# Graph block kernel: end sums on the vector engine, gathers and splits in another order, node table later

**Profiler page.** The page is one execution under the profiler, slowest core; times in us unless marked ns, Lnnn a source line. Parts: engine busy times, 40 slices in busy tenths (PEclk is TensorE's granted clock), DMA queues, the critical chain, the costliest instruction groups (busy, mean ns, idle before and its releaser), DMA issues.

```text
span 425.3 us, 5394 instructions
## 1 busy us (share of the span) xinstructions
PE 387.2 (91%) x1945; PEld 332.5 (78%) x1945; DVE 252.4 (59%) x721; ACT 145.1 (34%) x312; POOL 127.0 (30%) x165
## 2 busy tenths in 40 slices
PE   4999996999999999999998999999979999978390
PEld 3778895999888998988887989878969898755280
DVE  7858658333586234784672348746722487567745
ACT  3512411131215243422244543314354433154442
POOL 6101030010024610043749000457480002582025
PEclk9999999999999999999999999999999999999755
DMA  7200000300002300603424004343330021430113
GB/s 221 33 2 0 2 0 1 100 1 2 0 2 99 99 2 0 198 1 78 97 101 123 0 26 119 106 104 86 107 100 2 25 50 75 103 47 2 49 49 99
DMA packets 26943, 24.54 MB, mean 58 GB/s; under 512 B 2978, under 2 KB 20260, under 8 KB 26916
## 3 DMA queue, kind: packets, MB, share of 16 engines
q1 hardware_dynamic: 23348, 17.90, 13.8%
q0 software_dynamic: 2752, 6.29, 7.1%
q10 hardware_dynamic: 816, 0.00, 0.1%
HBM read 15.28 MB, written 8.91 MB: 57 GB/s over the span
## 4 chain that ended last, share of the span: by engine, by line
PE 61%; DVE 20%; POOL 9%; issue 4%; ACT 3%; DMA 2%; SPq 0%; DVEq 0%; POOLq 0%; ACTq 0%
PE yps L700 19%; PE left L768 14%; PE left L790 12%; PE att L700 7%; POOL rstd L399 3%; DVE tv L1222 3%; PE att L756 2%; DVE smg L1284 2%; POOL r L428 1%; PE att L797 1%; DMA x_rows<-y 1%; DVE y L1257 1%; POOL tv L417 1%; DVE tv L1216 1%; POOL tv L411 1%
## 5 line engine op out<-in xcount | busy, mean ns | idle before, releaser
L700 PE MATMUL yps<-rh,kth 128*128 128x384 f32 x192 | 65.9, 343 | 0.0
L700 PE MATMUL yps<-rl,kth 128*128 128x384 f32 x192 | 64.7, 337 | 0.0
L700 PE MATMUL yps<-rh,ktl 128*128 128x384 f32 x192 | 64.7, 337 | 0.0
L1188 DVE TENSOR_TENSOR y2l<-yps,y2h 128x256 fp32r<-128x256 f32 x32 | 13.5, 422 | 58.5 <-ACT y L551 58.4
L1180 DVE TENSOR_TENSOR ktl<-left,kth 128x512 fp32r<-128x512 f32 x32 | 22.0, 688 | 39.6 <-ACT kth L528 39.5
L469 POOL TENSOR_TENSOR avl<-tv,avh 128x512 fp32r<-128x512 f32 x6 | 8.8, 1473 | 106.9 <-ACT avh L571 106.9
L550 ACT ACTIVATE y2h<-yps 128x256 fp32r<-128x256 f32 x32 | 12.3, 384 | 77.7 <-PE yps L700 77.5
L700 PEld LDWEIGHTS yps<-rh,kth 128*128 128x128 f32 x192 | 36.5, 190 | 0.6 <-issue 0.2
L700 PEld LDWEIGHTS yps<-rl,kth 128*128 128x128 f32 x192 | 36.5, 190 | 0.4
L700 PEld LDWEIGHTS yps<-rh,ktl 128*128 128x128 f32 x192 | 36.4, 190 | 0.0
L528 ACT ACTIVATE kth<-left 128x512 fp32r<-128x512 f32 x32 | 19.1, 596 | 44.5 <-PE left L768 44.2
(11 more groups left out here) (295 smaller groups left out, 948.4 us busy)
## 6 DMA issues: line engine op xcount, KB each, us to landing
xraw<-in_x_dram SPq DMA_DIRECT2D x16, 256.0 KB, 4.1
x_rows<-y SPq DMA_DIRECT2D x12, 256.0 KB, 2.0
r<-x_rows SPq DMA_DIRECT2D x3, 1024.0 KB, 8.0
out_dram<-r SPq DMA_DIRECT2D x12, 256.0 KB, 2.3
u_rows_d<-tv SPq DMA_DIRECT2D x6, 256.0 KB, 2.1
r<-in_adj_dram SPq DMA_DIRECT2D x4, 256.0 KB, 3.5
out_dram<-xraw SPq DMA_DIRECT2D x4, 256.0 KB, 2.3
r<-u_rows_d,small POOLq DMA_INDIRECT x12, 5.5
```

Of the source, the lines that this page charges most:

```text
L700: mm = pe.matmul(out_ap, l, r, start=(i == 0), stop=(i == len(todo) - 1))
L1188: dve.tensor_tensor(y2l[:, rows, cols], ps[:, :, 2 * D:3 * D], y2h[:, rows, cols].bitcast(F32), ALU.subtract)
```

**Old kernel.**

| what | value |
|---|---|
| median of three runs | 426.84 us (425.99 to 426.94) |
| profiled execution | 427.06 us, span 425.3 us |
| PE busy | 387.2 us (91% of the span) |
| DVE busy | 252.4 us (59%) |
| ACT busy | 145.1 us (34%) |
| POOL busy | 127.0 us (30%) |
| chain that ended last | PE 61%, DVE 20%, POOL 9%, issue 4%, ACT 3%, DMA 2% |
| mean granted PE clock | 0.969 of full speed |

**Task.**

```python
def gnn(x, adj, alpha, w, d, fc_w, fc_b):
    h = einsum('bnd,ed->bne', x, fc_w) + fc_b
    alph = sigmoid(alpha)[:, None]
    w_eff = w * clip(d, 0, 1) @ w.T
    for _ in range(8):
        ax = einsum('nm,bmd->bnd', adj, h)
        h = h + 0.125 * (alph * 0.5 * (ax - h) + h @ w_eff - h + x)
    return h

def attention(H, W_lin, W_val, a, W_out, A0, src, dst):
    Xq, Xv = H @ W_lin.T, H @ W_val.T            # as 4 heads of 32
    e = einsum('behd,hd->beh', leaky_relu(Xq[:, src] + Xq[:, dst], 0.2), a)
    e = e + log(A0[src, dst] + 1e-8)
    attn = softmax of e over the edges with the same src
    Y = segment_sum(attn * Xv[:, dst], src)
    return Y @ W_out.T

x = layernorm(x + gnn(x, adj, ...))
x = layernorm(x + attention(x, ..., adj, src, dst))
```

**Modification.** Four things change. The sums of the edge ends (`add_ends`) move from POOL to DVE, behind the split of the first batch's results. On POOL the gathers of the nodes (`gather_z`) go ahead of and between the roots of the first norm, and the splits of the first two batches of the next chunk's `x` stand at the end of each body, ahead of the `avl` subtractions. In the prologue the node table is built by two calls of `node_counts` and one of `node_rows` further down DVE's order, where the whole of it stood in `edge_onehots`; ACT takes the norm of the second tile earlier. In the tail `gather_z` comes behind the roots of the last first norm, DVE's statistics of the second norm of chunk 2 (`z_stats`, `moments`) stand behind the `avl` subtractions and between the `u_lo` subtractions, and all four ACT normalisations of that chunk stand behind the `u_hi` copies, where two stood ahead of them.

```diff
                             ap=ends_u[:, t, s:s + 1], axis=0)).then_inc(ends_landed[t], 16)

-            def add_ends(cc):
-                for t in range(ET):
-                    pool.wait_ge(ends_landed[t], 32 * (cc + 1))
-                    pool.tensor_tensor(both_rows(t), both_rows(t), dst_rows(t), ALU.add).then_inc(ends_added, 1)
-
-            def gather_z(cc):
+            def gather_z(cc, tiles):

                 if cc == 0:
...
                 pool.wait_ge(u_stored, 16 * ET * (cc + 1))
                 pool.sem_inc(z_turn, 1)
-                for t in range(NT):
+                for t in tiles:
                     pool.indirect_dma_start(r2[:, t, :], None, u_rows_d, bass.IndirectOffsetOnAxis(
                         ap=node_u[:, t:t + 1], axis=0), compute_op=ALU.add).then_inc(z_landed[t], 16)
...

                     pool.wait_ge(x_lo, 1)
-                pool.wait_ge(x_loaded, 16 * NT * (c + 1))
-                if attend:
-                    split_x(c, 0)
+                if head:
+                    pool.wait_ge(x_loaded, 16 * NT)
+                    split_x(c, 1)
+                else:
                     if c >= 2:
-                        gather_z(c - 2)
+                        gather_z(c - 2, range(NT - 1))
                     rsqrt(0, c - 1, 0, 2)
-                split_x(c, 1)
-                if attend:
+                    if c >= 2:
+                        gather_z(c - 2, range(NT - 1, NT))
                     rsqrt(0, c - 1, 2, 2)
                 split_x(c, 2)
...
                         pool.indirect_dma_start(a_edge[:, t:t + 1], None, adj_flat,
                                                 bass.IndirectOffsetOnAxis(ap=idx_u[:, t:t + 1], axis=0)).then_inc(adj_picked, 16)
-                if attend:
+                else:
                     gather_ends(c - 1)
                     if c >= 2:
                         rsqrt(1, c - 2, 0, 2)
                         rsqrt(1, c - 2, 2, 2)
-                    add_ends(c - 1)
                 split_x(c, 3)
+                if c + 1 < CHUNKS:
+                    pool.wait_ge(x_loaded, 16 * NT * (c + 2))
+                    split_x(c + 1, 0)
+                    split_x(c + 1, 1)
                 if attend:
                     for p in range(2):
...

             def tail(cc):
-                gather_z(cc - 1)
                 rsqrt(0, cc, 0, 1)
                 rsqrt(0, cc, 1, 1)
...
                 rsqrt(0, cc, 2, 1)
                 rsqrt(0, cc, 3, 1)
+                gather_z(cc - 1, range(NT))
                 rsqrt(1, cc - 1, 0, 2)
                 rsqrt(1, cc - 1, 2, 2)
...

             def lin(cc, p, q_bank, v_bank):
+                if p == 0:
+                    need(act, u_stored, 16 * ET * cc)
                 act.wait_ge(lin_ready, 4 * cc + 2 * p + 1)
                 act.activation(tt[:, 2 * p:2 * p + 2, :], q_bank[:, :].rearrange("p (b e) -> p b e", b=2),
...

                     normalise(0, c - 1, 0, x1)
+                    normalise(0, c - 1, 1, x1)
                     baby_hi(c, 0, 1)
-                    normalise(0, c - 1, 1, x1)
+                    normalise(0, c - 1, 2, x1)
                     baby_hi(c, 0, 2)
                     xt_copy(c, 1)
-                    normalise(0, c - 1, 2, x1)
                 baby_hi(c, 1, 1)
                 baby_hi(c, 1, 2)
...
                 lin(cc, 1, *left)
                 exponential(cc)
-                for t in range(PAIRS):
-                    normalise(1, cc - 1, t, r2)
                 for p in range(2):
                     av_copy(cc, p)
                 for t in range(ET):
                     u_hi(cc, t)
-                for t in range(PAIRS, NT):
+                for t in range(NT):
                     normalise(1, cc - 1, t, r2)
                 for t in range(PAIRS):
...
             def edge_onehots():

-                for t in range(NT):
-                    for op, total, marks in ((ALU.is_le, upto_f, sme), (ALU.is_equal, has_f, smf)):
-                        ins = dve.tensor_scalar(marks[:, :], rows_f[:, 0:E], iota_c[:, t:t + 1], 0.0, op, ALU.add, accum_out=total[:, t:t + 1])
-                    link(ins)
-                link(dve.tensor_scalar(has_f, has_f, 1.0, None, ALU.min))
-                link(dve.tensor_scalar(upto_f, upto_f, -1.0 - E, None, ALU.add))
-                link(dve.tensor_tensor(upto_f, upto_f, has_f, ALU.mult))
-                dve.tensor_scalar(node_u, upto_f, float(E), None, ALU.add).then_inc(nodes_ready, 1)
                 dve.wait_ge(zero_stored, 16)
                 link(dve.tensor_tensor(same[:, 1:E], rows_f[:, 1:E], rows_f[:, 0:E - 1], ALU.is_equal))
...
                     ins = dve.tensor_scalar(apad[rows, h:h + 1], ones[rows, 0:1], a_c[rows, :], None, ALU.mult)
                 link(ins)
+
+            def node_counts(tiles):
+
+                for t in tiles:
+                    for op, total, marks in ((ALU.is_le, upto_f, sme), (ALU.is_equal, has_f, smf)):
+                        ins = dve.tensor_scalar(marks[:, :], rows_f[:, 0:E], iota_c[:, t:t + 1], 0.0, op, ALU.add, accum_out=total[:, t:t + 1])
+                    link(ins)
+
+            def node_rows():
+
+                link(dve.tensor_scalar(has_f, has_f, 1.0, None, ALU.min))
+                link(dve.tensor_scalar(upto_f, upto_f, -1.0 - E, None, ALU.add))
+                link(dve.tensor_tensor(upto_f, upto_f, has_f, ALU.mult))
+                dve.tensor_scalar(node_u, upto_f, float(E), None, ALU.add).then_inc(nodes_ready, 1)
                 dve.sem_inc(tv_free, 1)

...
                     ins = dve.bn_stats(st[:, k, t, b, :], rows[:, b * D:(b + 1) * D])
                 ins.then_inc(ln_stats[k], 1)
+
+            def add_ends(cc):
+                for t in range(ET):
+                    dve.wait_ge(ends_landed[t], 32 * (cc + 1))
+                    dve.tensor_tensor(both_rows(t), both_rows(t), dst_rows(t), ALU.add).then_inc(ends_added, 1)

             def z_stats(cc, t):
...
                 if head:
                     edge_onehots()
+                else:
+                    add_ends(c - 1)
                 baby_lo(c, 2, 1)
                 if head:
...
                 if head:
                     u_copy(1)
+                    node_counts(range(PAIRS))
                 else:
                     leaky(c - 1, 1, att[0])
...
                         ins = dve.tensor_scalar(log_rep[:, t, :], ones[:, :], log_c[:, t:t + 1], None, ALU.mult)
                     ins.then_inc(log_rep_ready, 1)
+                    node_counts(range(PAIRS, NT))
+                    node_rows()
                 else:
                     softmax_sum(c - 1)
...
                 x1_split(cc, 2, y2h, y2l, x1_last)
                 x1_split(cc, 3, y2h, y2l, x1_last)
-                for t in range(PAIRS):
-                    z_stats(cc - 1, t)
-                moments(1, cc - 1, 0, 2)
                 for b in range(CB):
                     gather_lo(cc, b, yps[:, b, :], *((gh[:, b, :], gl[:, b, :]) if b < 2 else (kth[:, 0, b - 2, :], ktl[:, 0, b - 2, :])))
...
                     dve.tensor_tensor(avl[:, 2 * p:2 * p + 2, :], vv[:, 2 * p:2 * p + 2, :],
                                       avh[:, 2 * p:2 * p + 2, :].bitcast(F32), ALU.subtract).then_inc(av_lo, 1)
-                for t in range(PAIRS, NT):
-                    z_stats(cc - 1, t)
+                z_stats(cc - 1, 0)
+                z_stats(cc - 1, 1)
+                u_lo(cc, 0)
+                z_stats(cc - 1, 2)
+                moments(1, cc - 1, 0, 2)
+                u_lo(cc, 1)
+                z_stats(cc - 1, 3)
                 moments(1, cc - 1, 2, 2)
-                for t in range(ET):
-                    u_lo(cc, t)
                 dve.wait_ge(ln_shift[1], NT * cc)
                 for t in range(NT):
```

**Forecast.** The prediction took PE to bound all four chunks, with the end passing between engines only in the tail. Its terms, -7.5 + 1.9 - 1.3 + 3.1 = -3.8 us, gave 423.0 us, range 419.5 to 426.2.

**After the run.** The kernel now needs 0.9% less time.

The changed kernel took 423.14 us (median of five runs, 422.16 to 423.46), where the kernel before took 426.84 (five runs, 425.99 to 428.45): a ratio of 0.991, 95% interval 0.988 to 0.994. The profiled execution took 422.16 us with a span of 420.4, 4.9 us under the span of before.

The account below looks back on a forecast made before the run.

Parts of the forecast that it names:

- The prologue, 3.2 us for the node table: Prologue: PE's 3.2 us wait for DVE, held by one-hot work with the node table in it, was counted as removed.
- The edge ends, 4.3 us: Two chunks: PE's 4.3 us wait for POOL's sums of the edge ends, behind second-norm roots, was counted as removed.
- The splits ahead of the avl subtractions, +1.9 us in chunk 2: Chunk 2: splits delay the x loads, avl ends some 4 us later, PE's slack hides about half: +1.9 us.
- The start of the tail, -1.3 us: Tail: DVE takes up PE's last output tile without being held by a norm waiting for a root: -1.3 us.
- The end of the tail, +3.1 us: End of tail: POOL's final roots wait for four tiles of ACT's normalising where two took 3.17 us: +3.1 us.

**Why the prediction was right, and which of its terms were off.**

The prediction was 423.0 us against 423.14 measured. The main cause of the gain is the one it named: TensorE, the bounding engine, no longer waits for GpSimd's sums of the edge ends (4.3 us in the profile of the kernel before) and for VectorE's work behind the node table (3.2 us). With the table alone put back the kernel took 427.36 us, with the sums alone put back on GpSimd 428.27 us, against 427.90 for the kernel before in the same session; so either of the two parts alone, undone, takes back about the whole net gain. That the forecast is only 0.1 us off is luck in part: the terms below were off by up to 1.8 us, to both sides, and the median of the kernel before alone was 426.84 us in one session and 427.90 in the next.

- **The prologue, 3.2 us for the node table: right.** PE came to chunk 1 earlier by 3.1 us, and the table's new places cost nothing: in DVE's timeline the two halves lie at 86.1 to 87.9 and 93.5 to 96.2 us, where DVE was waiting for PE or had slack.
- **The edge ends, 4.3 us: the waits were right, and the term too small by 1.8 us for the profiled executions.** The step counted the idle time alone. In the profile of the kernel before, the longer wait, 2.6 us, was followed by about 3.4 us in which PE was granted half its clock, and the work behind it up to the scores took 21.7 us instead of 19.95. With only the sums put back on GpSimd, waits of 4.0 us and the stretch at 0.50 both returned. Term by term this part was worth 1.7 + 2.6 + 1.8 us, about 6.0, between the two profiles; between the timed runs it was 4.1 us. The clock's share differs from one execution to the next: with only the sums put back, the three executions with a mean granted clock of 0.971 took 426.2 to 426.6 us, the two with 0.958 and 0.959 took 430.0 and 430.6. The Trainium skill, in TensorE: Matmul & The Clock Gate, section What's actually happening, says that the clock is set by how busy PE has been recently; the trace agrees here, as the clock was 1.00 before the idle time and 0.50 right behind it, but idle time does not account for every stretch (last section).
- **The splits ahead of the avl subtractions, +1.9 us in chunk 2: this step failed in its mechanism.** It took x to land near 268.5 us on the clock of the kernel before; it had landed by 264.1 on that of the changed one, which runs 3.4 us ahead there, about 1 us sooner than assumed, and PE waited only 0.3 us for avl; chunk 2 lost 0.9 us in all, where the sum had 1.9. The larger loss, 1.6 us, came in chunk 1, for which the sum had nothing: there the splits ran on GpSimd just as DVE multiplied out the softmax, and three DVE instructions with both inputs in SBUF took 0.71, 1.49 and 0.71 us instead of 0.42. PE's attention waits for the last of them. With the splits put behind the avl subtractions all three took 0.42 us and the kernel 419.66 us, 0.981 of the kernel before instead of 0.991. The cost of this part was thus about 2.5 us by the trace and not 1.9, and moving it off was worth more than the sum had allowed.
- **The start of the tail, -1.3 us: right.** The root that DVE needed no longer stood behind the gathers, and the last output tile was taken up 1.3 us sooner relative to what went before. With the tail put back to its old order 1.2 us of it were lost again.
- **The end of the tail, +3.1 us: right that GpSimd's final roots now wait for ACT, and lucky in the size.** ACT's 6.26 us of normalising stand ahead of the final roots, and 3.2 us are lost. But the step took the two tiles of the kernel before (3.17 us) as what these roots waited for, and they waited for VectorE's moments: the two tiles were done 2.4 us before the roots began. And the four tiles begin 2.4 us later behind the start of PE's `u_tile` than the two did (8.3 instead of 5.9 us), because ACT first waits for GpSimd's root of that norm. The sum had neither, and the two cancel. With the tail put back to its old order the kernel took 420.27 us, 0.983 of the kernel before: as a whole the tail part made the kernel slower, by some 2.4 us in the trace.

Between the two profiled executions the terms add to -3.1 - 6.0 + 2.5 - 1.3 + 3.2 = -4.7 us, against 4.9 in the spans and -3.8 in the sum: two misses, 1.8 us too little for the ends and 0.6 too little for the splits, partly cancel. The medians differ by 3.7 us. The changed kernel's median is 1 us above its profiled execution, which had the highest mean granted clock of its five (0.971; the others had 0.965 to 0.969 and took 0.7 to 1.3 us longer). So more time below full clock goes with the longer times; where it lay is not shown. It may be chunk 1, as the kernels with the table, the sums or the tail put back each show a half-clock stretch there behind the wait that the splits cause, and the kernel with the splits moved off does not.

**What to carry to other kernels.**

Price a wait of the bounding engine by what follows it as well as by its length: when TensorE stands still for some microseconds in the middle of dense work, look at the granted clock behind the gap (behind one of 2.6 us here the same work took 1.8 us longer). And before work is moved on GpSimd to a time when it was idle, look at what VectorE does then: two-input instructions with both inputs in SBUF were held up until GpSimd's instruction ended (0.71 to 1.49 us instead of 0.42), and if they lie on the path, the move costs more than the wait for its own result. A gain made of several parts should be taken apart: of the four parts tried here one by one, two were losses (the splits and the tail).

**What the runs showed of the hardware.**

- VectorE under GpSimd's work: in chunk 1 of the kernel with the sums put back on GpSimd, the first and the third of the softmax's last three DVE instructions ran 176.49 to 177.80 and 178.58 to 179.95 us; GpSimd's two subtractions in that stretch ended at 177.51 and 179.67. Each of the two, started during one, ended 0.3 us behind it, where such an instruction takes 0.42 us in all with GpSimd idle. In the changed kernel all three ended 0.3 us behind the cast or subtraction of GpSimd during which they started. The Trainium skill, in SBUF — State Buffer, section Who interferes with whom, has it that a DVE instruction with two SBUF inputs contends with a GpSimd instruction that reads SBUF, and that the one that comes second is blocked; these rows agree.
- A half-clock stretch came behind all five gaps of 2.5 to 2.8 us in PE's work ahead of the attention of chunk 1 or the ends of chunk 3 (one in the kernel before, two with the sums put back, one each with the tail and the table put back). None came behind the gap of 2.2 us in the changed kernel, nor behind the gap of 3.2 us in the prologue, which the kernel before and the one with the table put back have. And with the tail put back one came at 52.2 us, after 4.2 us in which PE was busy throughout, at a clock of 1.00. So the length of a gap alone does not tell whether it comes.
